# The shared expert's down products stand behind the first block's attention scores on TensorE, not ahead of them

## The chip, the cores and the metric

The kernel is one program on one core of one Trainium2 chip. The metric is the device time of one execution in microseconds. Three timed runs of the kernel before gave 5870.56, 5874.77 and 5882.34 us. The numbers below come from a fourth execution with the hardware profiler on.

## The reference

`x` is 128 graphs of 128 nodes of 128 features, fp32. Four layers are added to it one after the other:

```
x = x + L0_gnn(layernorm(x), adj, ...)        # dense graph attention, ELU
x = x + L0_ffn(layernorm(x), ..., edge_index) # edge attention (GAT) over 524288 edges mixes 4 experts
x = x + L1_gnn(layernorm(x), adj, ...)        # transformer block, 8 heads of 16, mask from adj
x = x + L1_ffn(layernorm(x), ...)             # shared expert + top 2 of 8 routed experts
```

Inside the last two, cut to what the change is near:

```
# L1_gnn
q, k, v = split(x @ Wqkv.T + bqkv);  scores = q*scale . k, -inf where adj and its transpose are 0
ctx = softmax(scores) @ v;           x1 = layernorm(x + ctx @ Wo.T + bo)
out = layernorm(x1 + relu(x1 @ W1.T + b1) @ W2.T + b2)
# L1_ffn
shared = gelu(x @ W1s + b1s) @ W2s + b2s
routed = sum over the top 2 of 8 experts of weight * (gelu(x @ W1p[e] + b1p[e]) @ W2p[e] + b2p[e])
out = shared + routed
```

## The kernel before

The program has three parts. The first half computes L0_gnn and the experts of L0_ffn chunk by chunk (a chunk is four graphs, called blocks here; there are 32 chunks) while VectorE sorts the edges by destination. The second half, from about 1500 us to 5070 us, is the one that is changed. The last part runs the routed experts over tiles of 512 tokens and adds their rows to the output.

The second half is a software pipeline over 36 iterations `i`. Iterations 0 to 3 and 32 to 35 are written out, 4 to 31 are a hardware loop of 28 turns. In iteration `i` five stages run side by side, each on its own chunk:

- **G**, chunk `i`: the edges. They come in groups of 1152, at least two for each block and almost always exactly two, so eight groups in an iteration. GpSimd gathers the node rows of a group (nine indirect DMAs, L618), SyncE copies them into a ring of eight slots, VectorE weights them and builds one-hot matrices (L1680 to L1688, L1618, L1623), TensorE looks up the destinations (27 narrow matmuls of 8 columns, L1063) and sums by destination (9 matmuls of 60 columns, L1081).
- **D**, chunk `i-1`: expert mixing, layernorm, mask, then v, k and q (L1230, L1232, L1234) and for each block q the scores of all eight heads (L1115 puts in the mask, L1117 multiplies), the greatest of each row (VectorE, L1708), the exponentials (ScalarE, L812), transposes (L1124) and context (L1129).
- **E**, chunk `i-2`: the last context, the output projection `attn` (L1255), residual and norm (`a1`, L1806).
- **F**, chunk `i-3`: the block's feed-forward (L1168, L1192), its norms (`a2`, L1785) and the router.
- **H**, chunk `i-4`: top 2, the places of the tokens (`slots`, ends with L1661), the shared expert: up (L1184), GELU (L841), down into PSUM bank `pB0` = `p6` (L1240, L1245), and VectorE's addition of it to x (`shared`, L1801).

No scheduler is at work: each engine's order is written out by hand in its own `iteration(i, G, D, E, F, H)`. There are four places per iteration, `first_group(q)` and `other_groups(q)` for q from 0 to 3, at which each engine takes its part of the edge groups; the steps of the other stages stand between them. The engines run through their lists in order and wait for each other on counting semaphores, one for each stage and engine, whose values have names: `TH "down"` is counted by TensorE when the down products are done, `TD "sc0"` when the scores of block 0 are, `AD "q"` by ScalarE when the queries lie in SBUF, `VH "slots"` by VectorE when `slots` is done.

On TensorE, the stretch between `other_groups(1)` and `other_groups(2)` is: v, k, q; down; first_group(2); attn; scores(0). On VectorE, the same stretch is: `negb` (L1782), `a2` and its norm, `slots`, first_group(2), greatest(0) (waits for `sc0`), the end of F's norm, `shared` (waits for `down`), other_groups(2). On ScalarE: v, the eight head-masked copies of k (L856), q (L860), F's normalisation (L785), exp(0) (waits for greatest(0)), the copies of the transposed probabilities.

Scores of block 0 need both halves of `pS`, the head-masked keys of all heads and the queries. down needs the GELU results, `mixT` and a free `pB0`.

Of the kernel before, what the change touches and what calls it, by code (L numbers as in the profile page):

```python
# [15 lines left out]
P = 128  # L16
# [67 lines left out]
def program(nc, a, NB, NE):  # L84
# [35 lines left out]
    with ExitStack() as ctx:  # L120
# [29 lines left out]
        w = {}  # L150
# [95 lines left out]
        res, a1, ctxs, ctxT = bufB, bufD, bufC, bufA  # L246
# [66 lines left out]
        pT, pB0, pB1 = p4[:, :], p6, p7  # L313
# [85 lines left out]
        qs = range(Q)  # L399
# [3 lines left out]
        AD = Steps(sem("scalar_d"), ["gate0", "xn", "xT", "v", "k", "q", "exp0", "PT0a", "PT0b", "exp1", "PT1a", "PT1b", "exp2", "PT2a", "PT2b", "exp3"], first=0)  # L403
        VE = Steps(sem("vector_e2"), ["ctx2", "ctx3", "a1", "norm1", "r1"], first=0)
        TE2 = Steps(sem("tensor_e2"), ["ctx2", "PT3a", "PT3b", "ctx3", "ctxT", "attn", "n1T"], first=0)
        AE2 = Steps(sem("scalar_e2"), ["PT3a", "PT3b", "res", "ctxT", "n1", "n1T"], first=0)
# [3 lines left out]
        VH = Steps(sem("vector_h"), ["gate", "sel", "slots", "shared"], first=0)  # L410
# [516 lines left out]
        def _(pe):  # L927
# [49 lines left out]
            for i in range(NCH + 2):  # L977
# [13 lines left out]
                if C:  # L991
                    pe.wait_ge(AC1.sem, AC1.at(cc, "xT1"))
                    for q in qs:
                        m = pe.matmul(p6[:, 16 + q * 24:16 + (q + 1) * 24], xTb[:, q * P:(q + 1) * P], wrow[:, :], start=True, stop=True)
# [6 lines left out]
                if B:  # L1001
                    pe.wait_ge(AB1.sem, AB1.at(cb_, "PT"))
                    for q in qs:
                        m = pe.matmul(p5[:, q * P:(q + 1) * P], xn_rows[cb_ % 2][:, q * P:(q + 1) * P], bufD[:, q * P:(q + 1) * P],
                                      start=True, stop=True)
# [5 lines left out]
                if B:  # L1011
                    pe.wait_ge(AB1.sem, AB1.at(cb_, "hpT"))
                    for q in qs:
                        pe.matmul(p5[:, q * P:(q + 1) * P], xT_of[cb_ % 2][:, q * P:(q + 1) * P], w["g_W1"][:, :], start=True, stop=False)
                        m = pe.matmul(p5[:, q * P:(q + 1) * P], hpT[:, q * P:(q + 1) * P], w["g_W2"][:, :], start=False, stop=True)
# [4 lines left out]
                if A:  # L1020
# [3 lines left out]
                    for q in qs:  # L1024
                        pe.matmul(p4[:, q * P:(q + 1) * P], bufA[:, q * P:(q + 1) * P], w["g_a2"], start=False, stop=False,
                                  skip_group_check=True)
                        m = pe.matmul(p4[:, q * P:(q + 1) * P], bufB[:, q * P:(q + 1) * P], bufA[:, q * P:(q + 1) * P],
                                      start=False, stop=True, skip_group_check=True)
# [11 lines left out]
            for u in range(TURN):  # L1040
                if u > 1:
                    pe.wait_ge(line_made, u - 1)
                for k in range(4):
                    m = pe.transpose(pR[:, 4 * (u % 2) + k, :], last_keys[:, u * T + k * P:u * T + (k + 1) * P], ident[:, :])
# [28 lines left out]
            def iteration(i, G, D, E, F, H):  # L1073
                d, e, f_, h = i - 1, i - 2, i - 3, i - 4
# [21 lines left out]
                def first_group(q):  # L1096
                    if G:
                        group(starts_of[q], (q - 1) % Q, first=isinstance(i, int) and i + q == 0)
                    elif D and q == 0:
                        last = pe.value_load(gstart[0:1, NB:NB + 1], min_val=2, max_val=2 * NP - 6)  # L1100
                        pe.wait_ge(VG.sem, VG.at(last - 1, "parts"))
                        sums_of(last - 1, Q - 1).then_inc(TG.sem, TG.n)
# [9 lines left out]
                def scores(q):  # L1112
                    for k in range(2):
                        out = (pS0, pS1)[k]
                        pe.matmul(out, identb[:, :], negb[:, q * P:(q + 1) * P].unsqueeze(1).broadcast_to([P, 4, P]), start=True, stop=False,  # L1115
                                  skip_group_check=True)
                        m = pe.matmul(out, queries[:, q * P:(q + 1) * P], keys_of[k].rearrange("p (h j) -> p h j", h=4)[:, :, q * P:(q + 1) * P],  # L1117
                                      start=False, stop=True, skip_group_check=True)
                    m.then_inc(TD.sem, 1)
# [12 lines left out]
                def rows_bias(out, k):  # L1132
                    pe.matmul(out[:, :], onesb[0:3, :], brow[:, k * P:(k + 1) * P].unsqueeze(1).broadcast_to([3, Q, P]), start=True, stop=False,
                              skip_group_check=True)
# [17 lines left out]
                if H:  # L1152
# [3 lines left out]
                    for q in qs:  # L1156
                        m = pe.transpose(pT[0:E1 + 1, q * P:(q + 1) * P], mixw[:, q, :], ident[:, :])
# [27 lines left out]
                if F:  # L1185
# [3 lines left out]
                    for k in range(FC):  # L1189
                        pe.wait_ge(AF.sem, AF.at(f_, f"relu{k}"))  # L1190
                        for q in qs:
                            m = pe.matmul(pB0[:, q * P:(q + 1) * P], ffh[k][:, q * P:(q + 1) * P], w["a_W2"][:, k, :],  # L1192
                                          start=False, stop=(k == FC - 1), skip_group_check=True)
                    m.then_inc(TF.sem, 1)
                if D:
# [7 lines left out]
                    for q in qs:  # L1203
                        m = pe.matmul(pS1[:, q * P:(q + 1) * P], mkb[:, q * P:(q + 1) * P], identb[:, :], start=False, stop=True, skip_group_check=True)
# [8 lines left out]
                if H:  # L1213
                    if E:
# [4 lines left out]
                              skip_group_check=True)  # L1219
                    for k in range(1, Q + 1):  # L1220
                        m = pe.matmul(pB1[:, k * E1:(Q + 1) * E1], onesb[:, :], selb[:, 0:Q + 1 - k, :].rearrange("p q e -> p (q e)"),
                                      start=False, stop=(k == Q), skip_group_check=True)
                    m.then_inc(TH.sem, 1)
                other_groups(1)
                if D:
                    if E:
                        pe.wait_ge(AE2.sem, AE2.at(e, "ctxT"))
                    pe.wait_ge(AD.sem, AD.at(d, "xT"))
                    for q in qs:
                        m = pe.matmul(pS0[:, q * P:(q + 1) * P], xT[:, q * P:(q + 1) * P], w["a_Wqkv"][:, 2 * P:3 * P], start=True, stop=True)  # L1230
                    m.then_inc(TD.sem, 1)
                    pe.matmul(pT, w["a_Wqkv"][:, P:2 * P], xT[:, :], start=True, stop=True).then_inc(TD.sem, 1)  # L1232
                    pe.wait_ge(VD.sem, VD.at(d, "negb"))
                    pe.matmul(pS1, w["a_Wqkv"][:, 0:P], xT[:, :], start=True, stop=True).then_inc(TD.sem, 1)  # L1234
                if H:
                    if F:
                        pe.wait_ge(VF.sem, VF.at(f_, "a2"))
                    pe.wait_ge(AH.sem, AH.at(h, "mixT"))
                    for q in qs:
                        pe.matmul(pB0[:, q * P:(q + 1) * P], mixT[:, q * P:(q + 1) * P], w["m_b2"][:, :], start=(q == 0), stop=False,  # L1240
                                  skip_group_check=True)
                    for k in range(FC):
                        pe.wait_ge(AH.sem, AH.at(h, f"gelu{k}"))
                        for q in qs:
                            m = pe.matmul(pB0[:, q * P:(q + 1) * P], hid1[:, k, q * P:(q + 1) * P], shared_W2[:, k, :],  # L1245
                                          start=False, stop=(k == FC - 1), skip_group_check=True)
                    m.then_inc(TH.sem, 1)
                first_group(2)
                if E:
                    if H:  # L1250
                        pe.wait_ge(VH.sem, VH.at(h, "slots"))
                    pe.wait_ge(AE2.sem, AE2.at(e, "ctxT"))
                    rows_bias(pB1, 0)
                    for q in qs:
                        m = pe.matmul(pB1[:, q * P:(q + 1) * P], ctxT[:, q * P:(q + 1) * P], w["a_Wo"][:, :], start=False, stop=True, skip_group_check=True)  # L1255
                    m.then_inc(TE2.sem, 1)
                if D:
                    pe.wait_ge(AD.sem, AD.at(d, "q"))
                    scores(0)
                other_groups(2)  # L1260
                if D:
                    probs_and_scores(0)
# [675 lines left out]
```

## Time and profile before

| what | value |
|---|---|
| median of the timed runs | 5874.77 us |
| the profiled execution's own time | 5872.98 us |
| its span, first to last instruction | 5871.2 us |
| PE busy | 4276.2 us (73%) |
| DVE busy | 3653.6 us (62%) |
| ACT busy | 2151.9 us (37%) |
| POOL busy | 2905.9 us (49%) |
| chain that ended last | PE 37%, DVE 29%, issue 15%, POOL 6%, DVEq 5%, ACT 4% |
| mean granted TensorE clock | 0.761 of full speed |

PE is TensorE, DVE VectorE, ACT ScalarE, POOL GpSimd, SP SyncE; a q behind an engine's name is its instruction queue. The busy shares are averages over the three parts.
Since all the work of the change lies in a loop, the timelines of one or two of its iterations are what is to be read. One iteration takes 105.3 to 108.6 us. The iteration shown below has its `negb` (L1782) at 3027.16 us.

### The profile page before, as it was taken

The page shows a single profiled execution, that of the slowest core. Times are in us where ns is not written, and L with a number is a line of the kernel's source. Part 1 is how long each engine was busy: PE and PEld are TensorE (multiplying, and loading weights), DVE is VectorE, ACT ScalarE, POOL GpSimd, SP SyncE. Part 2 cuts the span into 40 slices and gives each one's busy share as a digit, 9 for nine tenths or more (in the row PEclk, how much of TensorE's full clock was granted, in tenths as well). Part 3 has the DMA queues.
Part 4 walks back from the last instruction along what each step waited for, and adds up shares of the span by engine and source line. Part 5 has one row for each costly group of instructions (what it writes and reads, how often), then busy time and mean ns, then how long its engine had stood idle before and what let it go on. Part 6 is the DMA issues. An engine that isn't in the chain of part 4 may idle for free.

```text
span 5871.2 us, 111434 instructions
## 1 busy us (share of the span) xinstructions
PE 4276.2 (73%) x26352; PEld 3029.6 (52%) x26416; DVE 3653.6 (62%) x10334; ACT 2151.9 (37%) x4451; POOL 2905.9 (49%) x2874
## 2 busy tenths in 40 slices
PE   1777777776268878787877878778778777329994
PEld 1555555554145555555555555555555555217773
DVE  8888888775356666666666666666666675302213
ACT  1545555554013333333333333333333334114441
POOL 0000000000677777777676676676766734765552
PEclk9877888878556676777777777777777778669997
DMA  3000000001533333333333333333333322244447
GB/s 108 34 32 34 29 35 29 28 34 66 67 66 58 56 67 57 64 58 54 63 55 53 63 56 62 55 54 62 56 53 63 56 56 60 84 106 139 141 139 225
DMA packets 503011, 392.48 MB, mean 67 GB/s; under 512 B 176382, under 2 KB 404494, under 8 KB 502174
## 3 DMA queue, kind: packets, MB, share of 16 engines
q0 software_dynamic: 91136, 67.31, 11.7%
q1 hardware_dynamic: 273630, 184.58, 11.1%
q10 hardware_dynamic: 137920, 137.36, 8.3%
q14 instruction: 255, 2.09, 0.1%
q8 instruction: 70, 1.15, 0.1%
HBM read 263.68 MB, written 96.50 MB: 61 GB/s over the span
## 4 chain that ended last, share of the span: by engine, by line
PE 37%; DVE 29%; issue 15%; POOL 6%; DVEq 5%; ACT 4%; DMA 2%; SPq 1%; ACTq 0%; POOLq 0%
PE p L1319 4%; DVE spare L1360 4%; PE pS L1117 4%; POOL spare L618 3%; PE pS L961 3%; POOL xslot L627 3%; PE psG L1312 2%; PE p L1081 2%; PE pS L1312 2%; PE p L973 2%; PE p L1245 2%; PE psG L1063 2%; DVE X L1773 2%; DVEq L1668 1%; DVE nb_ L1391 1%
## 5 line engine op out<-in xcount | busy, mean ns | idle before, releaser
L618 POOL DMA_INDIRECT spare<-node_rows,gidx x2304 | 2360.4, 1024 | 929.1 <-issue 663.4
L1360 DVE TENSOR_TENSOR spare<-spare 128x2048 f32<-128x2048 f32 (+1 forms) x442 | 748.8, 1744 | 34.4 <-ACT spare L662 27.2
L603 POOL PARTITION_ALL_REDUCE gmall<-gmx x1 | 2.3, 2311 | 1414.4 <-DVE gmx L1539 1414.4
L1063 PE MATMUL psG<-dm,words 128*128 x6939 | 379.5, 172 | 402.7 <-issue 402.3
L1063 PEld LDWEIGHTS psG<-dm,words 128*128 (+1 forms) x6939 | 335.0, 103 | 469.8 <-issue 440.4
L638 POOL DMA_INDIRECT yrows<-big,small x288 | 282.9, 982 | 270.7 <-DVE sm L1872 198.4
L1081 PE MATMUL p<-spare,Og 128*128 x2304 | 375.8, 218 | 35.9 <-issue 16.7
L1129 PEld LDWEIGHTS p<-vext,spare 128*128 128x128 f32 x2048 | 367.0, 275 | 49.6 <-issue 43.1
L1680 DVE TENSOR_TENSOR pairw<-ring,psG 128x72 f32 x256 | 59.8, 234 | 526.0 <-issue 204.9
L1129 PE MATMUL p<-vext,spare 128*128 128x17 f32 x2048 | 369.9, 328 | 11.5 <-issue 7.2
L1618 DVE SCALAR_TENSOR_TENSOR Og<-ring_dst,pair_base,iota_rel 128x1152 bf16 x256 | 363.0, 1418 | 0.0
L627 POOL DMA_INDIRECT xslot<-spare x256 | 253.2, 989 | 201.7 <-issue 201.4
L812 ACT ACTIVATE big<-pS,nmax 128x128 f32<-128x128 f32 x1024 | 277.7, 383 | 179.0 <-DVE nmax L1708 177.9
L654 ACT ACTIVATE spare<-p 128x512 f32<-128x512 f32 x256 | 148.8, 594 | 515.0 <-PE p L1124 507.2
L1081 PEld LDWEIGHTS p<-spare,Og 128*128 x2304 | 231.7, 101 | 171.5 <-issue 54.2
L1708 DVE TENSOR_REDUCE nmax<-pS 128x8 f32<-128x1024 f32 x128 | 156.7, 1224 | 249.2 <-PE pS L1117 245.6
L1878 DVE TENSOR_TENSOR big<-p,small 128x512 f32<-128x512 f32 x72 | 49.8, 691 | 404.9 <-PE p L1319 404.9
L961 PE MATMUL pS<-xTb,big 128*128 128x512 f32 x512 | 272.9, 660 | 0.0
L1319 PE MATMUL p<-spare,hid 128*128 128x128 f32 x2304 | 269.0, 275 | 0.0
L1319 PEld LDWEIGHTS p<-spare,hid 128*128 128x128 f32 x2304 | 262.9, 192 | 0.0
L973 PE MATMUL p<-big,hid 128*128 128x128 f32 x2048 | 262.7, 281 | 0.0
L937 PE MATMUL p<-ident,big 128*128 128x128 f32 x128 | 35.7, 434 | 304.4 <-ACT big L737 304.4
(417 smaller groups left out, 8873.7 us busy)
## 6 DMA issues: line engine op xcount, KB each, us to landing
spare<-dst_line ACTq DMA_DIRECT2D x259, 288.0 KB
spare<-in_m_W SPq DMA_DIRECT2D x148, 256.0 KB, 4.2
spare<-node_rows,gidx POOLq DMA_INDIRECT x2304
expert_rows<-yb SPq DMA_DIRECT2D x32, 1024.0 KB, 4.3
yb<-expert_rows ACTq DMA_DIRECT2D x32, 1024.0 KB
ring<-spare SPq DMA_DIRECT2D x256, 126.0 KB
ring<-xslot SPq DMA_DIRECT2D x74, 264.0 KB
spare<-yrows SPq DMA_DIRECT2D x32, 512.0 KB, 8.5
```

Source lines behind the costliest of these rows:

```text
L618: pool.indirect_dma_start(out=stage[:, h, 0, k, :], out_offset=None, in_=node_rows, in_offset=bass.IndirectOffsetOnAxis(ap=gidx[:, h, k:k ...
L627: pool.indirect_dma_start(out=xslot, out_offset=bass.IndirectOffsetOnAxis(ap=row[:, ROW + o:ROW + o + 1].bitcast(U32), axis=0), in_=row[:, ...
L638: pool.indirect_dma_start(out=yrows, out_offset=bass.IndirectOffsetOnAxis(ap=dest[h][:, q:q + 1], axis=0), in_=yst[h][:, q, :], in_offset= ...
L812: m = act.activation(pexp[:, k, :], pS[:, k, :], ACT.Exp, bias=nmax[:, q, k:k + 1])
L961: pe.matmul(pS[:, 4 * f:4 * f + 4, :], w["f_W1"][:, e, f, :], xTb[:, :], start=True, stop=True).then_inc(TE.sem, 1)
L973: m = pe.matmul(p7[:, q * P:(q + 1) * P], hid[:, f, q * P:(q + 1) * P], w["f_W2"][:, e, f, :], start=False, stop=(f == 1), skip_group_chec ...
L1063: m = pe.matmul(d8[:, bass.ds(g % 2, 1), k * 8:(k + 1) * 8].rearrange("p o f -> p (o f)"), OT[:, bass.ds(g % 2, 1), k * P:(k + 1) * P].rea ...
L1081: m = pe.matmul(sums[:, q * 3 * VW:(q + 1) * 3 * VW], og(g)[:, k, :], values[:, :, :, k, :].rearrange("p o s f -> p (o s) f"), start=False ...
L1129: m = pe.matmul(ctxp[:, head * (HD + 1):(head + 1) * (HD + 1)], PTs[:, head, :], vext[:, q, head, :], start=True, stop=True)
L1319: m = pe.matmul(out[:, q * P:(q + 1) * P], hid1[:, f, q * P:(q + 1) * P], tile_W2[h][:, f, :], start=(f == 0 and q == 0), stop=(f == FC - ...
L1360: m = vec.tensor_tensor(y[o], x[0], x[1], op)
L1618: return vec.scalar_tensor_tensor(Og[:, bass.ds(g % OGS, 1), :, :].rearrange("p o k e -> p (o k) e"), dst, pair_base[:, bass.ds(g >> 1, 1) ...
```

## The change

The same instructions run, with the same operands and the same waits. On TensorE's list the block of `down` (wait for `a2`, wait for `mixT`, 4 products with the bias rows, 4 times a wait for a GELU and 4 products) moves from behind q to behind scores(0). No other engine's list changes.

```diff
@@ -1232,6 +1232,18 @@
                     pe.wait_ge(VD.sem, VD.at(d, "negb"))
                     pe.matmul(pS1, w["a_Wqkv"][:, 0:P], xT[:, :], start=True, stop=True).then_inc(TD.sem, 1)
+                first_group(2)
+                if E:
+                    if H:
+                        pe.wait_ge(VH.sem, VH.at(h, "slots"))
+                    pe.wait_ge(AE2.sem, AE2.at(e, "ctxT"))
+                    rows_bias(pB1, 0)
...
+                if D:
+                    pe.wait_ge(AD.sem, AD.at(d, "q"))
+                    scores(0)
                 if H:
                     if F:
                         pe.wait_ge(VF.sem, VF.at(f_, "a2"))
@@ -1245,18 +1257,6 @@
                     m.then_inc(TH.sem, 1)
-                first_group(2)
-                if E:
...
-                if D:
-                    pe.wait_ge(AD.sem, AD.at(d, "q"))
-                    scores(0)
                 other_groups(2)
```

TensorE, in the loop's body, behind q. `m_b` and `dn` are the bias rows and the mixing weights, `spare` and `hid` the down weights and the GELU results; L1087 is the head of a group:

```order
 L1233 REGISTER_ALU
 L1234 MATMUL pS<-xT,a_Wqkv 128x512
-L1237 ISA
-L1240 MATMUL p<-m_b,dn 128x128 x4
-L1245 MATMUL p<-spare,hid 128x128 x4
-L1243 REGISTER_ALU
-L1245 MATMUL p<-spare,hid 128x128 x12
 L1087 ISA
 L1089 REGISTER_ALU
```

The down products are gone from here; the first group of place 2 now follows q at once.

TensorE, in the loop's body, from attn (`a_Wo`) on, before. `parts` is the mask, `big` and `spare` are the keys, L1108 opens `other_groups(2)`:

```order
L1255 MATMUL p<-a_Wo,bufA 128x128 x4
L1258 REGISTER_ALU
L1115 MATMUL pS<-parts,identb 128x512
L1117 MATMUL pS<-big,xT 128x512
L1115 MATMUL pS<-parts,identb 128x512
L1117 MATMUL pS<-spare,xT 128x512
L1108 MATMUL p<-zerob,onesb 128x60
L1109 UNCONDITIONAL_BRANCH
```

The same place now:

```order
L1242 MATMUL p<-a_Wo,bufA 128x128 x4
L1245 REGISTER_ALU
L1115 MATMUL pS<-parts,identb 128x512
L1117 MATMUL pS<-big,xT 128x512
L1115 MATMUL pS<-parts,identb 128x512
L1117 MATMUL pS<-spare,xT 128x512
L1249 ISA
L1252 MATMUL p<-m_b,dn 128x128 x4
L1257 MATMUL p<-spare,hid 128x128 x4
L1255 REGISTER_ALU
L1257 MATMUL p<-spare,hid 128x128 x12
L1108 MATMUL p<-zerob,onesb 128x60
```

The down products (new lines L1252 and L1257) stand between the last product of the scores and the rest of the edge groups of place 2. The lines of attn move from L1255 to L1242. In the iterations without stage H (1 to 3) nothing changes but line numbers.

## Rows read from the trace of the kernel before

**Rows 1.** The chain that ended last, 3032 to 3045 us: start, us, what.
```profile
3033.52 3.77 PE p L1245 x32
...
3042.89 0.87 PE pS L1117 x2
3043.79 1.24 DVE nmax L1708
```

**Rows 2.** Timeline of PE, one iteration: start, us, engine, line, op, out<-in, [idle before <-releaser].
```profile
3027.54 2.07 PE L1230 MATMUL pS<-a_Wqkv,xT 128*128 128x128 f32 x8 [0.23 <-issue]
...
3031.11 1.33 PE L1234 MATMUL pS<-xT,a_Wqkv 128*128 128x512 f32 x2
...
3033.45 3.84 PE L1245 MATMUL p<-spare,hid 128*128 128x128 f32 x32
3037.13 1.38 PE L1063 MATMUL psG<-dm,words 128*128 x27
...
3040.44 1.16 PE L1255 MATMUL p<-a_Wo,bufA 128*128 128x128 f32 x8
...
3042.73 1.02 PE L1117 MATMUL pS<-spare,xT 128*128 128x512 f32 x2
...
3047.28 0.66 PE L1124 MATMUL p<-ident,big 128*128 128x128 f32 x4 [1.36 <-ACT big L812]
...
3053.81 0.65 PE L937 MATMUL p<-ident,spare 128*128 128x128 f32 x4 [3.29 <-ACT spare L785]
3059.10 1.77 PE L1063 MATMUL psG<-dm,words 128*128 x27 [4.64 <-issue]
```

**Rows 3.** Timeline of DVE, the same iteration.
```profile
3035.01 0.19 DVE L1661 TENSOR_REDUCE meta<-spare 128x4 f32<-128x32 f32 x1
...
3039.48 0.52 DVE L1623 TENSOR_SCALAR words<-spare,pair_base  x1
3043.79 1.23 DVE L1708 TENSOR_REDUCE nmax<-pS 128x8 f32<-128x1024 f32 x1 [3.79 <-PE pS L1117]
...
3052.12 0.69 DVE L1801 TENSOR_TENSOR X<-p,X 128x512 f32 x1 [0.23 <-DVE nbias L1408]
...
3057.30 0.52 DVE L1623 TENSOR_SCALAR words<-spare,pair_base  x1
```

**Rows 4.** Timeline of ACT, the same iteration.
```profile
3036.67 0.72 ACT L860 ACTIVATE xT<-pS,a_bqk 128x512 f32<-128x512 f32 x1
...
3046.57 0.66 ACT L812 ACTIVATE big<-pS,nmax 128x128 f32<-128x128 f32 x2
```

**Rows 5.** Timeline of DVE, the iteration whose negb is at 3239.65 us.
```profile
3257.53 1.23 DVE L1708 TENSOR_REDUCE nmax<-pS 128x8 f32<-128x1024 f32 x1 [5.03 <-PE pS L1117]
```

**Rows 6.** Timeline of PE, iteration 3, which has no stage H.
```profile
1856.95 1.32 PE L1234 MATMUL pS<-xT,a_Wqkv 128*128 128x512 f32 x2
1858.11 0.82 PE L1063 MATMUL psG<-dm,words 128*128 x27
...
1860.64 1.82 PE L1255 MATMUL p<-a_Wo,bufA 128*128 128x128 f32 x8
1863.30 0.61 PE L1115 MATMUL pS<-parts,identb 128*128 128x512 bf16 x1 [0.83 <-ACT xT L860]
```

**Rows 7.** Timeline of DVE, iteration 3.
```profile
1867.78 1.23 DVE L1708 TENSOR_REDUCE nmax<-pS 128x8 f32<-128x1024 f32 x1 [1.44 <-PE pS L1117]
```

**Rows 8.** Windows, iteration 3: PE, PEld, DVE, ACT, POOL busy (x), PEclk, DMA, GB/s.
```profile
1857.80:1860.20 2.40, 2.38 (x38) 1.50 (x35) 2.02 (x12) 2.40 (x5) 1.79 (x3) 1.00 0.40 68
1861.40:1867.40 6.00, 5.17 (x11) 2.38 (x11) 3.28 (x7) 3.36 (x7) 4.54 (x5) 0.50 0.39 62
```

**Rows 9.** Waits, 1800 to 4900 us: engine, line, waited for: total, times, longest.
```profile
POOL spare L618 <- SPq L512: 255.4, 121, 7.9
```

**Rows 10.** Timeline of POOL behind the loop: the first and last scatter (256 in all).
```profile
4904.09 1.02 POOL L627 DMA_INDIRECT xslot<-spare  x1 [120.80 <-issue]
...
5237.22 0.98 POOL L627 DMA_INDIRECT xslot<-spare  x1 [0.30 <-issue]
```

More of the change, by code:

```diff
@@ L1234, in iteration @@
                     pe.matmul(pS1, w["a_Wqkv"][:, 0:P], xT[:, :], start=True, stop=True).then_inc(TD.sem, 1)
+                first_group(2)
[4 more added lines that the diff above has]
+                    rows_bias(pB1, 0)
+                    for q in qs:
+                        m = pe.matmul(pB1[:, q * P:(q + 1) * P], ctxT[:, q * P:(q + 1) * P], w["a_Wo"][:, :], start=False, stop=True, skip_group_check=True)
+                    m.then_inc(TE2.sem, 1)
+                if D:
+                    pe.wait_ge(AD.sem, AD.at(d, "q"))
+                    scores(0)
                 if H:
@@ L1247, in iteration @@
                     m.then_inc(TH.sem, 1)
-                first_group(2)
-                if E:
[L1250 to L1256, printed above, removed]
-                if D:
-                    pe.wait_ge(AD.sem, AD.at(d, "q"))
-                    scores(0)
                 other_groups(2)
```

## The prediction

> **What bounds the kernel now.** I read the chain that ended last first. The page gives PE 37%, DVE 29% and issue 15% of the whole span, which says little, so I looked at it inside one turn of the loop. There it runs through the down products, the first group of place 2, attn and the scores, and goes over to DVE with the greatest of block 0 [rows 1]. So the products that are moved lie on the path. Next came the timelines of the three engines in the same turn. PE works without a gap from v to the end of the scores: q ends at 3032.44, the group begins at 3037.13, so down holds PE for 4.69 us; the group and attn follow, and the scores end at 3043.75 [rows 2]. DVE has finished `slots` at 3035.20 and its own group at 3040.00, and then sits idle for 3.79 us until the scores are there [rows 3]. ACT has the queries ready at 3037.39, six microseconds before the scores end [rows 4]. Nothing that the scores need is made by down. DVE works nearly without a gap from there to the next group but one, so what it gains at this wait is gained by everything behind it.
>
> The loop has 28 turns with a wait like this one. I listed all 28: in 19 it is 3.4 to 4.2 us, as in [rows 3] (mean 3.78), in 9 it is 4.75 to 5.3 us, as in [rows 5] (mean 5.03). Together 117 us, 4.18 a turn. The 9 are turns in which the fp32 products of the scores run at about half speed. Measured from `negb` (3027.16 in the turn shown), DVE is free at +12.85 and the scores arrive at +17.03 on average.
>
> **The change, part by part.** *1. down leaves the place behind q.* The group of place 2 begins at q's end, +5.1 on average (3032.44 is +5.28), instead of 4.7 later. It waits for DVE's previous group, which ended 0.1 us before `negb`. The group takes about 3.0 us (37.13 to 40.1 in [rows 2]) and ends at +8.1. attn waits for `slots`, done at +8.04 [rows 3], so it begins at once. At full clock it takes 1.5 us (3040.1 to 3041.6) and ends at +9.6. At half clock its eight passes take what those of v take, 2.07 us instead of 1.16 [rows 2], so it ends at +10.5.
>
> *2. A wait comes in front of the scores that is hidden now:* the queries, ready at +10.23 [rows 4]. Behind the waiting scores stand down, the rest of the edge groups of place 2 and the transposes. Nobody needs these before DVE has read the scores. The scores begin at +10.3 to +10.5.
>
> *3. How long the scores take is the disputed term.* At full clock 2.15 us (each half is a mask product and 1.02 us of fp32 products, overlapping; [rows 2]): done at +12.6, before DVE is free at +12.85. Then the whole wait of 4.18 goes. At half clock the nearest rows are those of iteration 3, which has no stage H and so already has the order of the changed kernel: v, k, q, group, attn, a wait of 0.83 us for the queries, scores. There the clock is 1.00 (2.4 GHz) during the group and 0.50 (1.2 GHz) from the end of attn through all of the scores [rows 8]; the scores start at 1863.30 and DVE gets them at 1867.78, 4.48 us later [rows 6, 7]. Iterations 1 and 2, without H too, look the same. From +10.3, 4.48 us give +14.8; since the clock may rise in the last of them I take +14.7, and DVE gains 17.03 - 14.7 = 2.3 us a turn.
>
> Which of the two? Before, 5 us of dense fp32 products (down) stand ahead of the group of narrow ones, and the clock survived group and attn in 19 turns of 28. Now only the last microsecond of q at full clock stands ahead of it: q takes 1.33 us where the same two passes of 512 columns take 1.02 at full clock [rows 2], and v before it runs at half, so the clock rises during q. The same 1.32 us for q is in iteration 3, and there the clock fell right behind the group [rows 6]. All three precedents ran the scores at half clock. I take half clock in 23 turns and full clock in 5.
>
> Here the Trainium skill speaks against that: "TensorE: Matmul & The Clock Gate", section "Why this matters for your kernels", asks only that there be no long idle gaps between bursts of matmuls. PE has no gap over 0.8 us in the new order either, so by that rule the clock stays up and the gain is the full one (the rival "full cover" below). In iteration 3 there was no gap between q and the end of attn [rows 6], and the clock fell all the same [rows 8]; I follow the trace.
>
> *4. down in its new place.* It begins when the scores end (+14.7, or +12.6) and takes 4.7 to 4.9 us, to +19.6 (+17.4). Behind dense scores the clock should be up. DVE wants it for `shared`, which today comes 8.33 us after greatest(0) (3043.79 to 3052.12 in [rows 3]): +23.0, or +21.2. Hidden by 3.4 us or more, price nothing.
>
> *5. What stands behind down is late:* the second group of place 2 (2.4 us) ends at +22.0 (or +19.8) where it ended at +18.8. Its results are wanted by DVE only in the first group of place 3, at about +35. The first transposes wait for exp(0), which ends 3.44 us after greatest(0) begins (3047.23 in [rows 4]), +18.1 in the new order; they start at +22.0 instead of +20.1. From there transposes, scores(1) and the second transposes take 3.2 us at full clock, 6.4 at half, and end at +25.2 to +28.4. Then PE has nothing to do until DVE's second group is done: today it idles 3.29 and 4.64 us [rows 2], and starts the first group of place 3 at +31.9, 1.3 us behind DVE's L1623 (3057.82). With DVE 2.3 us earlier it can start at +29.6. Even the slow case fits, with little to spare. Price nothing in the likeliest case; this cover is the first to go.
>
> *6. The edges.* GpSimd must deliver in a shorter turn. It waits 255 us between 1800 and 4900 for a free stage [rows 9], and 28 turns need 64 to 117 us of it. It stays ahead.
>
> *7. Where it counts.* Iterations 4 to 31 move the end of the loop. The changed order of iterations 32 to 35 does not count: by then GpSimd scatters for 333 us (4904.09 to 5237.22, [rows 10]), which starts at the end of the loop and outlasts them. All that is behind the loop moves with it.
>
> *Sum:* 23 x 2.3 + 5 x 4.1 = 52.9 + 20.5 = 73 us. The profiled execution took 5872.98 us (span 5871.2), 1.8 below the median of the timed runs, 5874.77. So 5872.98 - 73 = 5800 us.
>
> **The rivals.** *Full cover.* The clock stays up through group and attn, or rises again in attn, in nearly all turns. DVE never waits: 28 x 4.18 = 117 us, 5756 us. For it: in 19 of 28 turns the clock comes through the same group and attn today, and attn itself is dense. Against it: three precedents out of three.
>
> *Half of it is given back.* The scores run at half clock, the clock does not rise until down is half done, and PE's branch of step 5 gets late enough to set the start of place 3 at about +30.8 instead of +29.6. Gain 1.1 us a turn, 31 us, 5842 us. For it: step 5 has at most 1.2 us to spare there. Against it: long dense stretches such as v and k raise the clock today.
>
> *No change.* Another wait of the same turn is as late as this one: the second group, the ring or the DMAs. Against it: DVE's other waits in the turn are all behind PE or ACT steps which DVE itself releases. 5873 us, within 0.2%.
>
> *Slower.* down runs at half clock from its first product. The eight passes of v take 2.07 us at half clock where those of attn take 1.16 at full [rows 2], so its 40 passes take about 10 us instead of 4.8: scores to +14.7, down to +24.7, `shared` 1.7 us late for DVE, the group to +28, transposes and scores(1) at half clock to +34.4, the turning of x 1.1 more, and the first group of place 3 at +35.5 instead of +31.9. It decides from the point where PE's branch ends later than +31.9. Cost 3.6 us a turn, 28 turns, 101 us: 5974 us. For it: PE's dense stretch is cut up. Against it: between +10.5 and +19.6 PE would be dense without a break, and today the clock rises behind v and k, which together are half as long.
>
> **How the numbers follow.** My forecast, the mixed case: 0.60. Full cover 0.20. Half given back 0.10. No change 0.05. Slower 0.05. What a measurement of this kernel can tell from no change is about 0.2%, 12 us. So faster 0.90, same 0.05, slower 0.05. Within the forecast the gain goes from 28 x 2.0 = 56 (scores to +15.0) to 12 full-clock turns, 16 x 2.3 + 12 x 4.1 = 86, so 5787 to 5817. The range takes in full cover, 5756, and half of the given-back case, up to 5838.
>
> **What the profile after would show.** The first PE row behind q is the group's L1063, with no idle time. ACT L860 is named in front of L1115, with an idle time of 0 to 0.8 us, in every turn. The scores take 4.3 to 4.5 us in most turns. DVE's wait in front of greatest(0) falls from 4.18 to 1.9 us or so in those turns and to nothing in the others; `shared` waits for nothing. The wait of L1124 for ACT is gone. A turn takes 104.3 us on average instead of 106.9. The prediction is wrong if the scores are at full clock in most turns (too little gain), if DVE waits for down in front of `shared`, or if PE's group of place 3 no longer begins 1.3 us behind DVE's L1623.

## The result and the profile after

| | before | changed |
|---|---|---|
| median of the timed runs | 5877.67 us (4 runs, 5870.56 to 5882.34) | 5769.90 us (4 runs, 5767.23 to 5773.10) |
| the profiled execution's own time | 5872.98 us | 5773.10 us |
| its span | 5871.2 us | 5771.4 us |
| PE, DVE, ACT, POOL busy | 4276.2, 3653.6, 2151.9, 2905.9 us | 4313.0, 3657.6, 2150.1, 2913.8 us |
| DVE idle in front of L1708 until PE's L1117 | 245.6 us | 152.7 us |

The ratio is 0.9818 (95% interval 0.9801 to 0.9835): 108 us less between the medians, 100 between the two profiled executions. A second measurement of the changed kernel, on another chip, gave 5773.26 against 5878.61, ratio 0.9819 (0.9806 to 0.9833). So it became faster: 5769.90 us lies 30 us under the forecast of 5800, inside the whole range of 5756 to 5838, but outside the 5787 to 5817 that the mixed case gave itself.

The engines do the same work; what became less is a wait. The turn of the loop shown here has its `negb` at 2989.46 us. Timeline of PE of the changed kernel, from the end of q on (start, us, engine, line, op, out<-in, [idle before <-releaser]); it answers to [rows 2]:

```profile
2993.61 0.59 PE L1234 MATMUL pS<-xT,a_Wqkv 128*128 128x512 f32 x1
2994.04 0.82 PE L1063 MATMUL psG<-dm,words 128*128 x27
2994.93 1.45 PE L1081 MATMUL p<-spare,Og 128*128 x9
2997.57 0.39 PE L1133 MATMUL p<-brow,onesb 3*128 3x512 bf16 x1 [1.19 <-DVE meta L1661]
2997.88 1.16 PE L1242 MATMUL p<-a_Wo,bufA 128*128 128x128 f32 x8
2999.47 0.39 PE L1115 MATMUL pS<-parts,identb 128*128 128x512 bf16 x1 [0.43 <-ACT xT L860]
2999.70 1.83 PE L1117 MATMUL pS<-big,xT 128*128 128x512 f32 x2
3001.32 0.63 PE L1115 MATMUL pS<-parts,identb 128*128 128x512 bf16 x1
3001.75 1.74 PE L1117 MATMUL pS<-spare,xT 128*128 128x512 f32 x2
3003.42 1.15 PE L1252 MATMUL p<-m_b,dn 9*128 9x128 f32 x8
3004.50 3.84 PE L1257 MATMUL p<-spare,hid 128*128 128x128 f32 x32
...
3011.52 0.65 PE L1124 MATMUL p<-ident,big 128*128 128x128 f32 x4
...
3018.85 1.75 PE L1063 MATMUL psG<-dm,words 128*128 x27 [3.65 <-issue]
```

The group follows q at once and takes 2.3 us. PE then waits 1.19 us for `slots` (L1661) and, in front of the scores, 0.43 us for the queries (L860). Down comes behind the scores and takes as long as before. The transposes (L1124) had waited 1.36 us for exp(0) and wait for nothing now. The first group of place 3 still waits, 3.65 us here, and begins 1.3 us behind DVE's L1623 as before, so what was pushed back does not hold it up.

Timeline of DVE, the same turn, answering to [rows 3]:

```profile
3001.79 0.52 DVE L1623 TENSOR_SCALAR words<-spare,pair_base  x1
3003.53 1.23 DVE L1708 TENSOR_REDUCE nmax<-pS 128x8 f32<-128x1024 f32 x1 [1.22 <-PE pS L1117]
...
3011.87 0.69 DVE L1801 TENSOR_TENSOR X<-p,X 128x512 f32 x1 [0.23 <-DVE nbias L1408]
```

The wait in front of greatest(0) is 1.22 us instead of 3.79, and `shared` (L1801) waits for no down product. The chain of waits of the changed kernel in this turn (start, us, what) no longer holds down or attn. It goes through ScalarE's head-masked keys and queries into the scores, and between these rows, not shown, through ScalarE's own issues of DMAs (L769, L770, L867), 1.5 us in this turn. What moving those would bring was not measured.

```profile
2997.37 0.22 ACT spare L856
...
2998.69 0.73 ACT xT L860
2999.47 0.39 PE pS L1115
2999.86 1.67 PE pS L1117 x2
...
3003.53 1.24 DVE nmax L1708
```

The turns are of three kinds, told apart by the clock. The turn above is the first, of which there are 11. Timeline of DVE at greatest(0) in a turn of the third kind (the first row; 10 turns) and in one of the second (7 turns):

```profile
3209.61 1.22 DVE L1708 TENSOR_REDUCE nmax<-pS 128x8 f32<-128x1024 f32 x1 [0.53 <-PE pS L1117]
...
3314.19 1.23 DVE L1708 TENSOR_REDUCE nmax<-pS 128x8 f32<-128x1024 f32 x1 [1.95 <-PE pS L1117]
```

Windows of the changed kernel over the scores of block 0 in the three (PE, PEld, DVE, ACT, POOL busy, PEclk, DMA, GB/s), in the order first, second, third:

```profile
2998.90:3003.40 4.50, 4.07 (x8) 1.29 (x6) 2.85 (x5) 3.32 (x6) 3.34 (x3) 0.62 0.28 29
...
3310.20:3314.10 3.90, 3.90 (x7) 1.22 (x6) 1.63 (x4) 2.19 (x4) 3.04 (x3) 0.54 0.22 16
3207.00:3209.40 2.40, 2.40 (x6) 0.82 (x4) 1.68 (x4) 2.04 (x3) 1.79 (x3) 0.79 0.22 12
```

In the first kind attn runs at 2.4 GHz (1.16 us), and of the scores only the first mask product does (0.39 us); they end at +13.8 to +14.2 (measured from `negb`). In the second attn runs at 1.2 GHz (2.08 us) and ends at +10.7, later than the queries, and the scores end at +14.7 to +15.0. In the third attn runs at half clock, in four of the turns only for a part of it, and the clock rises again in the scores, which end at +13.3 to +13.6.

Averages over the 28 turns of the loop, each worked out from 28 rows of the timelines. A turn is counted from one `negb` to the next; the last reaches into iteration 32, which has no stage G, and is short (83.7 us before, 81.1 changed). Over the first 27 alone a turn takes 106.9 and 103.3 us.

| us a turn | before | changed |
|---|---|---|
| scores of block 0 reach DVE (from `negb`) | 17.03 | 14.02 |
| DVE's wait for the scores of block 0 | 4.19 | 1.16 |
| DVE's wait for the scores of block 2 | 1.27 | 1.58 |
| DVE's wait for the scores of block 3 | 2.15 | 1.44 |
| PE's wait for `slots` in front of attn | 0 | 0.87 |
| whole turn | 106.1 | 102.6 |

3.0 of the 3.5 us a turn come from the wait that the change was about, 0.7 from the wait in front of greatest(3), and 0.3 is lost again in front of greatest(2). 28 turns of 3.55 us are 99 us, which is the difference of the profiled executions.

### The profile page after: what moved, and what is told of

The parts are those of the page before. It is cut to its first block, busy times and chain, and to the rows that moved or that the text cites. A ratio compares the mean times of both kernels' runs of the same rounds, so it can differ in the third digit from the quotient of the medians.

```text
span 5771.4 us, 111497 instructions
## 1 busy us (share of the span) xinstructions
PE 4313.0 (75%) x26415; PEld 3049.1 (53%) x26416; DVE 3657.6 (63%) x10334; ACT 2150.1 (37%) x4451; POOL 2913.8 (50%) x2874
## 4 chain that ended last, share of the span: by engine, by line
PE 33%; DVE 30%; issue 16%; POOL 7%; DVEq 5%; ACT 4%; DMA 3%; SPq 1%; ACTq 1%; POOLq 0%
PE p L1319 4%; DVE spare L1360 4%; PE pS L1117 4%; POOL spare L618 3%; PE pS L961 3%; POOL xslot L627 3%; PE psG L1312 2%; PE pS L1312 2%; PE p L973 2%; DVE X L1773 2%; DVE nb_ L1391 1%; DVE nb_ L1390 1%; PE p L1129 1%; DVEq L1668 1%; PE p L937 1%
## 5 line engine op out<-in xcount | busy, mean ns | idle before, releaser
L1708 DVE TENSOR_REDUCE nmax<-pS 128x8 f32<-128x1024 f32 x128 | 156.7, 1225 | 156.4 <-PE pS L1117 152.7
```

## The experiments

All of them only rearrange TensorE's list in the iteration, unless said otherwise. The first four, short:

```diff
 scores_first:    q; down; scores(0); first_group(2); attn; other_groups(2)
 attn_behind_old: q; down; first_group(2); scores(0); attn; other_groups(2)
 no_down_new:     as changed, but of down only the 4 products with the bias rows
 down_late:       q; first_group(2); attn; scores(0); other_groups(2); transposes and scores(1); down
```

**scores_first: the scores right behind down.**

> TensorE's order in place 2: v, k, q, down, scores(0), group, attn, the other groups. Theory A (the gain is the shortened wait of VectorE in front of greatest(0), set by when the queries are ready and by TensorE's clock during the scores): down ends at +9.9, the queries are ready at +10.2, the scores run at full clock right behind dense products and end at +12.5; VectorE is free at +12.85 and never waits. 28 x 4.2 = 117 us under the kernel before, 5745 to 5765 us, 5 to 30 us under the changed kernel. Group and attn end at +17, wanted by VectorE at +21. Rival B (the order of the narrow group and attn matters for the end of the turn; what stands behind the scores is late): no better than the changed kernel, 5770 us or more.

Measured: 5779.41 us against 5871.03 (ratio 0.9841, 0.9827 to 0.9854), no better than the changed kernel. Yet the place itself did all that theory A said. Timeline of PE at these scores:

```profile
3000.21 0.39 PE L1115 MATMUL pS<-parts,identb 128*128 128x512 bf16 x1 [0.34 <-ACT xT L860]
3000.43 1.02 PE L1117 MATMUL pS<-big,xT 128*128 128x512 f32 x2
...
3002.37 1.22 PE L1063 MATMUL psG<-dm,words 128*128 x27
```

And the timeline of DVE in the same turn, where no wait stands in front of greatest(0):

```profile
3002.28 0.52 DVE L1623 TENSOR_SCALAR words<-spare,pair_base  x1
3002.72 1.22 DVE L1708 TENSOR_REDUCE nmax<-pS 128x8 f32<-128x1024 f32 x1
```

The scores of block 0 run at full clock in 28 turns of 28 and DVE never waits at greatest(0): +12.77 instead of +14.02. Up to greatest(2) this order stays 1.3 us ahead of the changed one. At greatest(3) the lead is gone. Timeline of DVE at greatest(3), one of the turns:

```profile
3247.49 1.22 DVE L1708 TENSOR_REDUCE nmax<-pS 128x8 f32<-128x1024 f32 x1 [2.21 <-PE pS L1117]
```

The timeline of PE ahead of it, with the transposes and the scores of block 3 at the end:

```profile
3241.18 1.95 PE L1129 MATMUL p<-vext,spare 128*128 128x17 f32 x16 [0.26 <-issue]
3242.98 0.82 PE L1124 MATMUL p<-ident,big 128*128 128x128 f32 x4
3243.59 0.63 PE L1115 MATMUL pS<-parts,identb 128*128 128x512 bf16 x1
3244.02 1.92 PE L1117 MATMUL pS<-big,xT 128*128 128x512 f32 x2
```

1.92 us for two passes of the scores is the slow level. The wait here is 2.53 us a turn against 1.44 in the changed kernel, and the scores of block 3 run at full clock in none of 28 turns, against 10 in the changed kernel. That accounts for a part only: of the lead of 1.3 us at greatest(2), 0.9 is lost in PE's row before the scores of block 3 begin (+46.47 against +46.90) and 0.5 in the scores themselves (3.82 us against 3.34 from the first mask product to the last fp32 one, which is 2.3 us at full clock). B's time came out, and its words on the end of the turn fit; it had not named greatest(3). A had expected the gain to last.

**attn_behind_old: the kernel before with attn behind the scores.**

> The kernel before with attn behind the scores: v, k, q, down, group, scores(0), attn. Theory A: the scores begin 1.5 us earlier, at +12.9, and end at +15.1 at full clock, so VectorE's wait falls from 4.2 to 2.5 us: 42 to 55 us under the kernel before, 5820 to 5835 us. Rival (the clock, not the place, makes the difference): it falls in other turns than before, and the gain is anything from 0 to 80 us.

Measured: 5799.30 us (ratio 0.9873, 0.9858 to 0.9888), 72 us less, more than theory A's 42 to 55. The scores reach DVE at +15.03 instead of +17.03. 1.5 us of that are the place; the rest is the clock, since the scores ran at full clock in 28 turns, against 19 before. These 2.0 us make 56 of the 72. The wait at greatest(3) fell too, from 2.15 to 1.36 us, and the one at greatest(2) rose from 1.27 to 1.67. So the clock's share must be read turn by turn; a mean level cannot be carried over from one order to the next.

**no_down_new: what down costs at its new place.**

> The changed kernel without the 16 products of down with the weights (the 4 with the bias rows stay and count the semaphore; the shared expert is left out of the result). Theory A: down is wholly hidden at its new place, so the time stays at that of the changed kernel within 10 us, 5760 to 5780 us; the second group of place 2 and the first transposes come 3 to 4 us earlier and nobody is waiting for them. Rival B (the place behind the scores costs something, the gain is partly given back): 28 or more us less, under 5742 us.

Measured: 5774.02 us (0.9835, 0.9820 to 0.9850), the changed kernel's time. 16 products, 3.8 us of TensorE in each turn, taken out, and no gain that this measurement can tell (its interval is 9 us to either side). DVE's waits at greatest(0), (2) and (3) are 1.25, 1.62 and 1.45 us, those of the changed kernel within 0.1. The clock did not stay the same: the scores of block 1 run at full clock in 3 turns, against 18 with down in front of them, but DVE never waits for them. Behind the scores, down is hidden, as steps 4 and 5 of the prediction had it. Rival B falls.

**down_late: how far down can be pushed.**

> down still further back, behind scores(1) and the second transposes: v, k, q, group, attn, scores(0), other groups, transposes, scores(1), transposes, down. Theory A: the transposes wait for exp(0) at +17.5, end at about +21.5, down ends at +26.4; VectorE wants it at +22.3 for shared and waits 4.1 us: 28 x 4.1 = 115 us over the changed kernel, 5870 to 5900 us. Rival (VectorE has slack at shared, it waits for something else further on anyway): within 30 us of the changed kernel.

Measured: 5934.78 us (1.0104, 1.0088 to 1.0119), 165 us over the changed kernel and 35 over the top of theory A's range. Timeline of PE at down's last place:

```profile
3291.67 1.15 PE L1255 MATMUL p<-m_b,dn 9*128 9x128 f32 x8
3292.75 3.84 PE L1260 MATMUL p<-spare,hid 128*128 128x128 f32 x32
3297.56 0.65 PE L937 MATMUL p<-ident,spare 128*128 128x128 f32 x4 [0.97 <-DVE X L1801]
```

The timeline of DVE in the same turn, at `shared`:

```profile
3296.74 0.69 DVE L1801 TENSOR_TENSOR X<-p,X 128x512 f32 x1 [5.12 <-PE p L1260]
```

DVE waits for down in front of `shared`, 5.2 us a turn, so this wait is real. DVE is ready for `shared` at +22.5 and down ends at +27.6; in the changed kernel it ends at +18.8 and `shared` begins at +22.3, so there it had 3.4 us to spare. I had a wait of 4.1: the first transposes and scores(1) in front of down run at a partly lower clock (scores(1) 2.9 us from its first fp32 product on, where I had 2.1). And 5.2 us a turn are 146 of the 165 us; the waits at greatest(0) and (3) grew too, by 0.4 and 0.9 us, and the one at greatest(2) shrank by 0.5. Theory A's mechanism, mis-sized.

The next four, measured together:

```diff
 changed_again: the changed kernel
 down_split:    q; first half of down; first_group(2); attn; scores(0); second half of down; other_groups(2)
 new_g3:        changed, with other_groups(3) moved to the end of the iteration, behind scores(3) and the router
 first_g3:      scores_first, with other_groups(3) moved likewise
```

**changed_again.**

> The changed kernel itself once more, on the chip on which the next three run, so that they can be set against it. 5765 to 5780 us.

Measured: 5773.26 us, ratio 0.9819. Its averages by turn are those of the table above within 0.04 us.

**down_split: do dense products in front keep the clock up?**

> The changed kernel with the first half of down (bias rows and two of four parts) back in front of the first group of place 2, the other half behind the scores. Theory A (dense products in front of the narrow group keep the clock up through group and attn): the scores of block 0 start later, at +12.4, but run at full clock, about 2.1 us, in nearly all turns; they end at +14.6, 0.5 later than in the changed kernel, so 10 to 20 us slower than it. Rival (the level during the scores has nothing to do with what stands in front): the scores stay at 3.4 us on average and end at +15.9, 50 us slower than the changed kernel.

Measured: 5845.42 us (0.9946, 0.9931 to 0.9962), 72 us slower than the changed kernel, more than either text said; the rival came nearer. Timeline of PE, one turn:

```profile
3013.79 1.02 PE L1234 MATMUL pS<-xT,a_Wqkv 128*128 128x512 f32 x2
3014.74 1.15 PE L1240 MATMUL p<-m_b,dn 9*128 9x128 f32 x8
3015.83 2.05 PE L1245 MATMUL p<-spare,hid 128*128 128x128 f32 x16
3017.71 1.50 PE L1063 MATMUL psG<-dm,words 128*128 x27
3019.37 1.48 PE L1081 MATMUL p<-spare,Og 128*128 x9 [0.16 <-issue]
3020.84 0.58 PE L1133 MATMUL p<-brow,onesb 3*128 3x512 bf16 x1
3021.35 2.08 PE L1254 MATMUL p<-a_Wo,bufA 128*128 128x128 f32 x8
```

q and the half of down run at full clock (q 1.02 us), attn behind the group at half (2.08 us where it takes 1.16, in 27 turns; 1.90 in the other). The scores run at half but for their first mask product in 26 turns, and in two the clock rises within them. They start 2.9 us later than in the changed kernel and take 0.4 us longer, so they reach DVE at +17.37. The windows of this turn (columns as above) give a granted clock of 1.00 over the dense part and 0.50 over attn and scores:

```profile
3014.00:3017.50 3.50, 3.50 (x25) 2.64 (x24) 2.85 (x20) 3.50 (x6) 2.59 (x4) 1.00 0.21 11
3021.40:3027.00 5.60, 5.60 (x15) 3.60 (x15) 1.12 (x3) 1.43 (x2) 4.38 (x5) 0.50 0.29 36
```

So my notion that dense products in front of the narrow group keep the clock up is false as a rule: 4.7 us of them were enough in 19 turns of 28 in the kernel before, 3.0 us in none. The wait at greatest(3) fell to 0.51 us a turn here, with the scores of block 3 at full clock in 26 turns, so a part came back.

**new_g3: the group out of the row in front of scores(3).**

> The changed kernel with the later groups of place 3 on TensorE behind the scores of block 3, the last transposes and the router, at the end of the turn. Theory: what is left of VectorE's wait in front of greatest(3) (1.44 us a turn) is TensorE's row of narrow group, context(1), transposes and scores(3); without the group in it, the wait goes, and the scores have denser products in front. 1.4 us x 28 = 40 us or a little more under the changed kernel, 5720 to 5740 us. Rival (greatest(3) waits for exp(2) anyway, or the first group of the next turn comes too late for VectorE): no gain, 5770 us or more.

Measured: 5748.75 us (0.9778, 0.9763 to 0.9793), 24.5 us under changed_again, less than the 40 expected. Timeline of PE at the scores of block 3:

```profile
3231.83 0.66 PE L1124 MATMUL p<-ident,big 128*128 128x128 f32 x4 [0.52 <-ACT big L812]
3232.32 0.38 PE L1115 MATMUL pS<-parts,identb 128*128 128x512 bf16 x1
3232.54 1.02 PE L1117 MATMUL pS<-big,xT 128*128 128x512 f32 x2
```

The timeline of DVE in the same turn, at greatest(3):

```profile
3235.81 1.22 DVE L1708 TENSOR_REDUCE nmax<-pS 128x8 f32<-128x1024 f32 x1
```

The wait in front of greatest(3) is gone, 1.44 us a turn, and the scores of block 3 run at full clock in all 28. The turn is only 0.8 us shorter: 0.2 us are lost again at greatest(2), 0.2 behind greatest(3), and the rest in shares of about 0.1. The theory was right in its mechanism and too large in its size.

**first_g3: both together.**

> down, scores(0), group, attn in place 2, and the later groups of place 3 at the end of the turn. Theory: the order with the scores right behind down took 1.25 us a turn off the wait at greatest(0) and lost it again at greatest(3), where VectorE waited 2.53 us a turn, with scores(3) at half clock in every turn. If that loss is in TensorE's row in front of scores(3), it goes with the group: 2.5 x 28 = 70 us under the order with scores first (5779), so 5700 to 5720 us, and under new_g3 by 15 to 35 us. Rival (the clock takes back what one place gains at whichever scores come next): same time as new_g3 within 10 us.

Measured: 5740.93 us (0.9761, 0.9748 to 0.9774), 8 us under new_g3. That is the lowest median of all, but the two intervals overlap. The 28 turns have no wait at greatest(0), but 2.07 us at greatest(2) (1.58 in the changed kernel) and 0.71 at greatest(3). The scores of block 2 take 4.3 us on average, those of block 1, which nobody waits for, 3.7. Expected were 5700 to 5720. The rival's time came out: what one place gains, the next scores give back.

The last two. old_g3 is the kernel before with `other_groups(3)` at the end of the iteration; attn_behind_new is

```diff
 attn_behind_new: q; first_group(2); scores(0); attn; down; other_groups(2)
```

**old_g3: where the changed kernel's extra gain comes from.**

> The kernel before with one difference: the later groups of place 3 stand at the end of the turn on TensorE, as in new_g3. It asks where the changed kernel's gain beyond the wait at greatest(0) comes from. Theory: the change takes 3.0 us a turn off the wait at greatest(0), and 0.5 us more at greatest(3), where the wait fell from 2.15 to 1.44 us. With the group gone from in front of scores(3) there is no wait at greatest(3) to shorten, so old_g3 lies above new_g3 (5749) by the 3.0 us alone, 28 x 3.0 = 84 us: 5825 to 5840 us. Rival (the rest of the gain came from something else in the turn that the change also shortens): old_g3 above new_g3 by 100 us or more, 5850 us or more.

Measured: 5846.63 us (0.9942, 0.9928 to 0.9955), 98 us over new_g3: between the two texts. The timelines say why. Neither of the two waits at greatest(3) (0.04 us a turn and none), as the theory wanted, but the scores of block 0 reach DVE at +17.64 in old_g3 and at +14.07 in new_g3: 3.57 us a turn, 28 times, is 100 us. It is all at greatest(0), and more than 3.0 there, since the scores in old_g3 run at half clock at least in part in all but one turn, where the kernel before had 19 turns at full clock. Timeline of PE of old_g3, attn and the scores of block 0:

```profile
3238.35 1.35 PE L1255 MATMUL p<-a_Wo,bufA 128*128 128x128 f32 x8
...
3239.92 1.91 PE L1117 MATMUL pS<-big,xT 128*128 128x512 f32 x2
```

The timeline of DVE in the same turn, at greatest(0):

```profile
3243.39 1.23 DVE L1708 TENSOR_REDUCE nmax<-pS 128x8 f32<-128x1024 f32 x1 [4.78 <-PE pS L1117]
```

Nothing ahead of the scores is ordered otherwise than in the kernel before within this stretch. A change two places away, in the iteration's end, set the level of these scores in nearly all turns.

**attn_behind_new: attn too behind the scores.**

> The changed kernel with attn behind the scores too: v, k, q, group, scores(0), attn, down. TensorE stands idle from +8.1 until the queries are ready at +10.2. If what sets the end of the scores is their start and the clock, and attn at half clock holds them back by 0.5 us in the turns in which it ends at +10.7: scores from +10.2 at half clock to +14.3, in all turns the same, 10 us slower to 5 us faster than the changed kernel, 5765 to 5785 us. If the idle time in front pulls the clock down where it now rises during the scores (10 turns of 28, +13.4): 0.3 to 0.9 us a turn lost, 5780 to 5795 us.

Measured: 5806.69 us (0.9878, 0.9862 to 0.9893), about 35 us slower than the changed kernel, worse than either text said. PE stands idle for 3.0 us a turn in front of the scores. They begin as soon as the queries are ready, and the clock rises within them in no turn, where in the changed kernel it did in 10. Timeline of PE, one turn:

```profile
3004.62 0.40 PE L1115 MATMUL pS<-parts,identb 128*128 128x512 bf16 x1 [3.10 <-ACT xT L860]
3004.85 1.88 PE L1117 MATMUL pS<-big,xT 128*128 128x512 f32 x2
```

The first mask product still runs at full clock in 20 turns, what follows at half, so the scores reach DVE at +14.22 instead of +14.02. This is the mechanism of the second text, and it explains 6 of the 35 us. The wait at greatest(2) is 0.3 us longer, and what the turn loses besides (0.74 us in all in the profiled execution, whose own time was 5797.99) lies in shares of a few tenths in several places.

## Why the prediction was right, and where it was not

**Point by point.** *What bounds the kernel*: right. down, group, attn and scores were on the path, and the time went out of DVE's wait in front of greatest(0). *Step 1*, the group behind q at once: right, with no idle time. That attn would begin at once behind it: wrong. The group ended at about +7.2, not at +8.1, and PE waited for `slots` in every turn, 0.2 to 1.4 us (1.19 in the one shown), so the new order does have gaps above the 0.8 us that I had allowed. They cost nothing, as attn begins when `slots` is done either way. *Step 2*, the wait for the queries: seen in the 11 turns of the first kind (0.43 us in the one shown) and, with 0.16 us, in one of the third, but not in every turn as I wrote. In the other 16, attn at half clock holds the scores.

*Step 3 failed*, in its size. I had 23 turns at 2.3 us and 5 at 4.1, 2.6 on average. The runs showed 3.0. In no turn do the scores run at full clock from start to end, so full cover never came, and in 10 the clock rises within them, which ends them at +13.4: 1.3 us earlier than I had for a slow turn. In 11 more the scores start at +9.8 to +10.1, since attn ran at full clock and the queries were ready earlier there, and end at +14.0 rather than at +14.7. Only 7 turns are as slow as I had taken 23 to be. So the wait fell to nothing in no turn, where I had 5 such, and stayed at 1.9 to 2.1 us in 7, where I had 23. The step took one level from three turns of the prologue and laid it over the loop; the loop has a mix of levels, before and after.

*Steps 4 and 5*, down hidden in its new place and PE's branch with room: right. Down ends 3.4 us ahead of `shared`, no_down_new shows the price to be nothing, and down_late shows a place where it is not. *Step 6*: right; GpSimd's wait for a free stage fell from 255 to 141 us. *Step 7*: right; the loop's 28 turns account for all of the difference.

*Missing in the sum* was greatest(3), where 0.7 us a turn went, against 0.3 lost at greatest(2). I had found only greatest(0) to be moved by the change and took the other waits as fixed. In the changed kernel the scores of block 3 run at full clock in 10 turns, before in none, and take 3.34 us on average instead of 3.83: that is 0.5 of the 0.7 us. Timeline of PE of one of these turns of the changed kernel:

```profile
3036.88 1.02 PE L1117 MATMUL pS<-big,xT 128*128 128x512 f32 x2
```

The timeline of DVE in the same turn, at greatest(3):

```profile
3039.01 1.23 DVE L1708 TENSOR_REDUCE nmax<-pS 128x8 f32<-128x1024 f32 x1 [0.39 <-PE pS L1117]
```

So 28 x 3.0 = 84 us where I had 73, and 15 us from the rest of the turn, for which I had no term: 20 us gained at greatest(3), 9 lost at greatest(2), and a few in small shares. Both errors have the same sign. With 99 us instead of 73, the loop alone puts the time at 5774, below the 5787 to 5817 of the mixed case; that 5770 lies in the whole range is owed to its lower end, which stood for full cover, and full cover did not happen.

**The rivals.** Full cover (5756) had too much at greatest(0), though its time was the closer: 5770 lies 14 us from it and 30 from mine. Its rule, from the Trainium skill ("TensorE: Matmul & The Clock Gate", section "Why this matters for your kernels"), would have the clock stay up while PE has no long gap. The traces do not bear that out here: in down_split there is no gap over 0.2 us from q to the scores, and the granted clock goes from 1.00 to 0.50 within it. In the changed kernel the gap in front of attn is longest, 1.1 to 1.4 us, in just the 11 turns in which attn keeps full clock. Half given back, no change and slower did not come; that the level would stay low into down was wrong, since down took 3.84 us in the changed kernel as before.

**What stays open.** That the wait at greatest(0) fell by 3.0 us a turn because down left the row in front of it is shown: the products are the same, and taking them out at the new place changes nothing. That the same instructions run at two levels is shown too. How much of the differences at greatest(2) and (3) the levels make is worked out from the durations of the scores alone, and in scores_first they leave 0.9 of 1.3 us unexplained. What decides at which of the four scores the clock is low is not shown. It depends on more than what stands directly in front: old_g3 changed it from two places away. No run changed the clock and nothing else, so the clock as the cause of what scores_first and first_g3 gave back is read from durations and not shown by an intervention.

## What to carry to other kernels

Find the wait of the engine that has the least slack, and ask of each instruction in front of its releaser whether that releaser needs it. Hidden dense work belongs behind the one product that another engine is waiting for, and both its windows, its own consumer's and that of what it pushes back, should be read from the trace: here down had 3.4 us to spare, and one place further it cost 165 us. With a clock that moves between two levels, size such a change by turns at each level, all of them, and expect part of a gain to appear or vanish at places that were not touched. Judge an order by the whole turn, not by the wait that it shortens: the order without any wait at greatest(0) was no faster than the one that leaves 1.16 us there. And when the likeliest case has a range of its own, ask after the result whether that one held, not only the wide one.

## What the runs showed of the hardware

The scores of one block, identical instructions, take 2.3 us from the first mask product to the last fp32 one at a granted clock of 1.00 (2.4 GHz) and 4.45 at 0.50 (1.2 GHz, seven turns of attn_behind_new); where the level moves within them, anything between. The products of down ahead of the row of narrow ones did not hold the clock in proportion to their length: without them (the changed kernel) attn ran at full clock throughout in 11 turns of 28, with 3.0 us of them (down_split) in none, with 4.7 us (before) in 26, 19 of these with the scores at full clock too. Nor does the order of the row decide it: with one order of the row, attn was at full clock throughout in 26 turns of the kernel before and in 2 of old_g3; with the other, in 11 turns of the changed kernel and in 26 of new_g3. In down_split the clock fell with no gap over 0.2 us in the row. And where the turns became alike, as in new_g3, the same scores had the same level in nearly every turn (block 1 and 3 full, block 0 and 2 not), while the kernel before and the changed one run through a mix of two or three kinds of turns.
